# Router logits as eight extra columns of the output projection, and a new order of the first keys and queries

### Which function is being tuned?

```python
x = x + tanh(g_xattn) * xattn(ctx, ctx, layernorm(x))   # 16 heads of 8; out @ wo.T + bo at its end
t = layernorm(x).reshape(-1, 128)
logits = t @ switch_w + switch_b                         # (2048, 8)
prob = softmax(logits); e = argmax(prob)                 # one expert for each row
y = gelu(t @ w1[e] + b1[e]) @ w2[e] + b2[e]
x = x + tanh(g_ffn) * (y * max(prob)).reshape(x.shape)
```

### What was edited?

The logits of a row are `rstd * (x1 - mean) @ switch_w + switch_b`. With `switch_w` less its column means (`sw_c`), the mean drops out, so `x1 @ sw_c` can be had as eight more columns of the projection: `wvo` gets `wvo @ sw_c` beside it, and `x_sb` gets `x @ sw_c` (found from the normed rows, times their deviation `std1`) plus `out_bias @ sw_c`. The residual addition then yields 136 columns, and `route` scales the last eight. The per-sequence transpose, copy and multiplication go; one block of matmuls and three VectorE operations at `b == 2` come. In the prologue the context is one load, the first queries stand ahead of the keys of groups 1 to 3, `switch_w` is loaded earlier, and statistics of groups 2 and 3 move ahead.

```diff
 # loads
-            sp.dma_start(ctx_t[:, 0:J, :], ctx_in[:, 0:J, :]).then_inc(ld_ctx[0], 16)
+            sp.dma_start(ctx_t[:, :, :], ctx_in).then_inc(ld_ctx, 16)
             load_x(1)
+            sp.dma_start(sw_sb[:, :], switch_w).then_inc(ld_router, 16)
...
-            sp.dma_start(ctx_t[:, J:B, :], ctx_in[:, J:B, :]).then_inc(ld_ctx[1], 16)
 # TensorE, prologue
+            pe.wait_ge(ld_router, 16)
+            pe.wait_ge(pad_ready, 1)
+            pe.matmul(M0[:, 0:E], column_mean[:, :], sw_sb[:, :], start=True, stop=True).then_inc(mean_mm, 1)
             pe.wait_ge(wbd_done, 1)
+            pe.wait_ge(ld_ctx, 16)
             keys(0)
             norms(0)
-            keys(1)
             queries(0)
-            keys(2)
-            keys(3)
+            for g in range(1, G):
+                keys(g)
             pe.wait_ge(wog_done, 1)
-            pe.matmul(bank[0][:, 0:D], wbd_v, wo_g[:, :], start=True, stop=True).then_inc(wvo_mm, 1)
+            pe.matmul(M1[:, 0:D], wo_g[:, :], wbd_v, start=True, stop=False, skip_group_check=True)
+            pe.matmul(M1[:, D:2 * D], wbd_v, wo_g[:, :], start=False, stop=True, skip_group_check=True).then_inc(wvo_mm, 1)
 # TensorE, attention
-                pe.matmul(O_PLACE.get(b, M0)[:, 0:D], attn_t[:, b % 2, :], wvo[:, :], start=True, stop=True).then_inc(wo_mm, 1)
-            def norm_transpose(b, k):
-                pe.wait_ge(xn2_done, b + 1)
-                pe.transpose(N_PLACE.get(b, M0)[:, 0:P], rows[:, b, D:2 * D], ident[:, :]).then_inc(x2t_mm, 1)
+                pe.matmul(O_PLACE.get(b, M0)[:, 0:D + E], attn_t[:, b % 2, :], wvo[:, :], start=True, stop=True).then_inc(wo_mm, 1)
+            def router_rows():
+                pe.wait_ge(q_done, G)
+                for g in range(G):
+                    window = sw_pad[:, VROWS - E - g * E:2 * VROWS - E - g * E]
+                    for j in range(J):
+                        pe.matmul(M0[j * VROWS:(j + 1) * VROWS, 0:P], window, xn1_t[:, g, j, :], start=g == 0, stop=g == G - 1,
+                                  skip_group_check=True)
+                pe.transpose(M0[:, P:2 * P], out_bias[:, :], ident[:, :]).then_inc(xs_mm, 1)
+            def router_back():
+                pe.wait_ge(xs_copied, 1)
+                pe.transpose(M0[:, 2 * P:3 * P], xs_t[:, 0, :], ident[:, :])
+                pe.matmul(M0[:, 3 * P:3 * P + E], xs_t[:, 1, :], sw_c, start=False, stop=True, skip_group_check=True)
+                pe.matmul(M0[:, 3 * P + E:3 * P + 2 * E], wvo_t, sw_c, start=False, stop=True,
+                          skip_group_check=True).then_inc(xs_back, 1)
-            def router(b):
-                pe.wait_ge(x2t_done, b + 1)
...
-                pe.matmul(N_PLACE.get(b, M0)[:, 0:E], xn2_t[:, b % 2, :], sw_sb[:, :], start=True, stop=True).then_inc(lg_mm, 1)
 # VectorE, prologue
             stats(1)
+            stats(2)
             round_queries(0)
-            norms(1)
             dve.wait_ge(tanh_done, 1)
             dve.wait_ge(obias_mm, 1)
...
+            norms(1)
 # VectorE, attention
+            def route(b):
+                dve.wait_ge(rstd2_done, b + 1)
...
+                dve.scalar_tensor_tensor(logits[:, b, :], rows[:, b, X1_AT + D:X1_AT + D + E], rstd2[:, b % 2:b % 2 + 1],
+                                         sbias[:, :], ALU.mult, ALU.add).then_inc(lg_done, 1)
                 if 0 <= b - 2 < B:
                     normalise(b - 2)
+                if b == 2:
+                    router_parts()
                 if 0 <= b - 3 < B:
                     norm(b - 3, b - 3)
+                    route(b - 3)
                 if 0 <= b - 2 < B:
                     residual(b - 2, b - 2)
...
-                if 0 <= b - 3 < B:
-                    router_bias(b - 3)
-                    n = group_ending(b - 3)
-                    if n is not None:
-                        group_experts(n)
+                n = group_ending(b - 3)
+                if n is not None:
+                    group_experts(n)
```

More of the change, by code:

```diff
@@ L119, in flamingo_layer @@
     ROW = 2 * D + 2
-    SCALE_AT, TOKEN_AT = 2 * D, 2 * D + 1
+    TOKEN_AT, SCALE_AT, NORM_AT, X1_AT = 0, 1, 2, 2 + D
     PER_BANK = 512 // L
@@ L169, in flamingo_layer @@
         wo_g = sb("wo_g", [P, D])
-        wvo = sb("wvo", [P, D])
+        both = sb("both", [P, 2 * D + E])
+        wvo_t, wvo = both[:, 0:D], both[:, D:2 * D + E]
+        column_mean = sb("column_mean", [P, P])
+        sw_pad = sb("sw_pad", [P, 2 * VROWS - E])
+        sw_c = sw_pad[:, VROWS - E:VROWS]
+        std1 = sb("std1", [P, B])
+        xs_t = sb("xs_t", [P, 2, P])
         bo_bc = sb("bo_bc", [P, D])
@@ L178, in flamingo_layer @@
         b2_bc = sb("b2_bc", [P, E, D])
-        rows = sb("rows", [P, B, ROW])
+        rows = sb("rows", [P, B, ROW + E])
         ctx_t = sb("ctx_t", [P, B, L])
         k_t = sb("k_t", [P, B, L])
-        x_sb = sb("x_sb", [P, B, D])
+        x_sb = sb("x_sb", [P, B, D + E])
         stats1 = sb("stats1", [P, B, 6])
@@ L191, in flamingo_layer @@
         xn1 = w1_sb[:, :, :].rearrange("p e f -> p (e f)")[:, 0:B * D].rearrange("p (b d) -> p b d", b=B)
-        xn1_t = sb("xn1_t", [P, 2, J, P])
+        xn1_t = sb("xn1_t", [P, G, J, P])
         q_t = sb("q_t", [P, B, P])
@@ L278, in flamingo_layer @@
         M0, M1 = bank[6], bank[7]
-        K_BANK = [bank[i] for i in (5, 4, 2, 1)]
+        K_BANK = [bank[i] for i in (5, 4, 5, 3)]
         XT_BANK = [bank[3], M0, M0, M0]
@@ L286, in flamingo_layer @@
         ld_small, ld_misc = sem("ld_small"), sem("ld_misc")
-        ld_ctx, ld_x = [sem(f"ld_ctx{n}") for n in range(2)], [sem(f"ld_x{g}") for g in range(G)]
+        ld_ctx, ld_x = sem("ld_ctx"), [sem(f"ld_x{g}") for g in range(G)]
         ld_v = [sem(f"ld_v{g}") for g in range(G)]
-        ld_router, ld_w2, ld_b1, ld_b2 = sem("ld_router"), sem("ld_w2"), sem("ld_b1"), sem("ld_b2")
+        ld_router, ld_sbias, ld_w2, ld_b1, ld_b2 = sem("ld_router"), sem("ld_sbias"), sem("ld_w2"), sem("ld_b1"), sem("ld_b2")
         passed = sem("passed")
@@ L323, in flamingo_layer @@
             sem("wo_mm"), sem("x1_done"), sem("st2_done"), sem("mv2_done"), sem("safe2_done"), sem("rstd2_done"), sem("xn2_done"))
-        x2t_mm, x2t_done, lg_mm, lg_done = sem("x2t_mm"), sem("x2t_done"), sem("lg_mm"), sem("lg_done")
+        lg_done = sem("lg_done")
+        pad_ready, mean_mm, swc_done = sem("pad_ready"), sem("mean_mm"), sem("swc_done")
+        std1_done, xs_mm, xs_copied, xs_back, xs_done = (
+            sem("std1_done"), sem("xs_mm"), sem("xs_copied"), sem("xs_back"), sem("xs_done"))
         token_set, guard_ready, guarded = sem("token_set"), sem("guard_ready"), sem("guarded")
@@ L356, in rank_place @@
             size = (GROUPS[n][1] - GROUPS[n][0]) * E
-            return M0[:, P:P + size] if n < N_G - 1 else M1[:, 0:size]
-        early_ends, late_ends = M0[:, 2 * P:2 * P + E], M1[:, 2 * P:2 * P + E]
+            return M0[:, 2 * P:2 * P + size] if n < N_G - 1 else M1[:, 0:size]
+        early_ends, late_ends = M0[:, 3 * P:3 * P + E], M1[:, 2 * P:2 * P + E]
         V_PLACE = {B - 1: bank[4]}
         O_PLACE = {B - 1: bank[5]}
-        N_PLACE = {B - 3: bank[3], B - 1: bank[5]}
         def group_ending(s):
@@ L399, in add_out_bias @@
             js = slice(g * J, g * J + J)
-            pool.tensor_tensor(x_sb[:, js, :], x_sb[:, js, :],
+            pool.tensor_tensor(x_sb[:, js, 0:D], x_sb[:, js, 0:D],
                                out_bias[:, :].rearrange("p (a d) -> p a d", a=1).broadcast_to([P, J, D]),
@@ L430, in load_x @@
                 js = slice(g * J, g * J + J)
-                sp.dma_start(x_sb[:, js, :], x[js].rearrange("b s d -> s b d")).then_inc(ld_x[g], 16)
+                sp.dma_start(x_sb[:, js, 0:D], x[js].rearrange("b s d -> s b d")).then_inc(ld_x[g], 16)
             def load_values(g):
@@ L512, in _ @@
                                    fill=0.0, base=rows_each - 1, channel_multiplier=-1).then_inc(const_done, 1)
+            pool.memset(column_mean[:, :], 1.0 / D).then_inc(pad_ready, 1)
+            pool.memset(sw_pad[:, :], 0.0).then_inc(pad_ready, 1)
             pool.memset(shift[:, :, :], 0.0).then_inc(pad_zero, 1)
@@ L544, in _ @@
             build_keys(pool, 1, 1)
+            first_inverse_std(2)
             pool.iota(tile_no[:, :], pattern=[[1, TILES]], base=0, channel_multiplier=0,
@@ L568, in _ @@
             pool.wait_ge(token_set, 1)
+            first_inverse_std(3)
+            pool.wait_ge(rstd1_done, G)
+            pool.tensor_tensor(std1[:, :], safe_var1[:, :], rstd1[:, :], ALU.mult).then_inc(std1_done, 1)
             def count_group(n):
@@ L583, in scatter_row @@
                     out=table, out_offset=bass.IndirectOffsetOnAxis(ap=slot_int[:, b:b + 1], axis=0),
-                    in_=rows[:, b, :], in_offset=None,
+                    in_=rows[:, b, 0:ROW], in_offset=None,
                     bounds_check=E * PART - 1, oob_is_err=False
@@ L761, in attention @@
                     norms(b + 1)
```

(117 more changed lines are left out.)

41 lines of the change are left out of this document (7 added, 34 removed).

### What did one profiled run look like?

The page is one execution under the profiler, slowest core; times in us unless marked ns, Lnnn a source line. Parts: engine busy times, 40 slices in busy tenths (PEclk is TensorE's granted clock), DMA queues, the critical chain, the costliest instruction groups (busy, mean ns, idle before and its releaser), DMA issues.

```text
span 183.7 us, 5511 instructions
## 1 busy us (share of the span) xinstructions
PE 150.6 (82%) x1877; PEld 118.1 (64%) x1878; DVE 119.5 (65%) x404; ACT 81.1 (44%) x237; POOL 96.4 (52%) x185
## 2 busy tenths in 40 slices
PE   7559772999999999899999976635898999999920
PEld 2235441587777777677767765314897999999920
DVE  3704998067777897688888858667067666776420
ACT  5127542355444554564445340101864565565600
POOL 7790467018633468853788424875024545545550
PEclk9999997599999999999999999555599999999996
DMA  5299999891000001100011100118654343330000
GB/s 138 81 383 420 371 285 297 153 358 40 4 0 4 4 4 58 59 2 4 29 46 49 58 4 0 58 52 237 204 161 120 86 114 83 87 115 20 30 8 0
DMA packets 12826, 19.40 MB, mean 106 GB/s; under 512 B 2161, under 2 KB 8564, under 8 KB 12800
## 3 DMA queue, kind: packets, MB, share of 16 engines
q1 hardware_dynamic: 11296, 15.90, 28.5%
q0 software_dynamic: 1504, 3.17, 4.9%
HBM read 14.84 MB, written 4.68 MB: 106 GB/s over the span
## 4 chain that ended last, share of the span: by engine, by line
PE 49%; DVE 22%; POOL 8%; DMA 6%; issue 6%; SPq 4%; ACT 3%; DVEq 0%; POOLq 0%
PE ps_t L1076 11%; PE ps_t L1063 6%; PE ps L966 6%; PE ps_e L1063 5%; PE ps_t L896 5%; DVE shift L1171 4%; DMA ctx_t<-in_ctx_t 4%; DVE rden L1180 3%; PE ps L848 3%; POOL row_table L582 2%; DVE w_sb L1138 2%; DMA w_tile<-in_L_ffn_w 2%; PE ps_e L880 2%; PE ps L921 2%; PE ps_t L907 2%
## 5 line engine op out<-in xcount | busy, mean ns | idle before, releaser
L677 POOL DMA_INDIRECT out_rows<-res,tok x23 | 22.4, 976 | 29.1 <-DVE res L1397 28.1
L420 POOL TENSOR_TENSOR k_bd<-k_t,halfmask 128x512 f32<-128x512 f32 (+1 forms) x32 | 22.4, 722 | 25.3 <-PE ps_t L907 24.2
L750 ACT ACTIVATE probs<-ps_t 128x512 f32<-128x512 f32 (+1 forms) x48 | 23.3, 531 | 9.3 <-PE ps_t L907 9.3
L1076 PE MATMUL ps_t<-w_sb,hid 128*128 x184 | 25.1, 280 | 0.6 <-ACT hid L805 0.5
L1076 PEld LDWEIGHTS ps_t<-w_sb,hid 128*128 128x128 f32 x184 | 22.8, 195 | 1.3 <-issue 1.3
L896 PE MATMUL ps_t<-q_t,k_bd 64*128 64x128 f32 (+1 forms) x320 | 22.1, 280 | 1.5 <-ACT probs L750 1.5
L896 PEld LDWEIGHTS ps_t<-q_t,k_bd 64*128 64x128 f32 (+1 forms) x320 | 18.8, 183 | 4.5 <-issue 2.6
L582 POOL DMA_INDIRECT row_table<-rows,slot_int x16 | 16.6, 1040 | 5.7 <-issue 5.7
L1171 DVE TENSOR_REDUCE shift<-ps_e 128x12 bf16<-128x924 f32 x16 | 17.8, 1109 | 0.8 <-DMA sbias<-in_L_ffn_switch_b 0.6
L805 ACT ACTIVATE hid<-ps_e,b_sb 128x128 f32<-128x128 f32 x48 | 13.7, 367 | 7.7 <-PE ps_e L1063 7.3
L805 ACT ACTIVATE hid<-ps_t,b_sb 128x128 f32<-128x128 f32 x44 | 12.5, 367 | 9.0 <-PE ps_t L1063 8.2
(11 more groups left out here) (198 smaller groups left out, 281.7 us busy)
## 6 DMA issues: line engine op xcount, KB each, us to landing
v_cols<-in_ctx_v SPq DMA_DIRECT2D x4, 960.0 KB, 10.0
gat<-row_table SPq DMA_DIRECT2D x23, 129.0 KB, 2.1
w_sb<-in_L_ffn_w SPq DMA_DIRECT2D x1, 2048.0 KB, 9.4
w_tile<-in_L_ffn_w SPq DMA_DIRECT2D x5, 256.0 KB, 3.4
row_table<-guard SPq DMA_DIRECT2D x1, 1032.0 KB, 11.5
x_sb<-in_x SPq DMA_DIRECT2D x4, 256.0 KB, 5.4
b_bc<-in_L_ffn_b SPq DMA_DIRECT2D x1, 512.0 KB, 6.8
ctx_t<-in_ctx_t SPq DMA_DIRECT2D x1, 462.0 KB, 6.7
```

The source lines that it names most:

```text
L420: last = nc.gpsimd.tensor_tensor(k_bd[:, k % 2, part].rearrange("p (h l) -> p h l", h=HH), src[:, :, keys], mask[:, :, keys], ALU.mult)
L677: pool.indirect_dma_start(out=out, out_offset=bass.IndirectOffsetOnAxis(ap=tok[:, t:t + 1].bitcast(U32), axis=0), in_=res[t % RING][:, :], ...
L750: act.activation(probs[0:rows_used, b % 2, c0 * P:c1 * P], bank[3 + n][0:rows_used, 0:(c1 - c0) * P], ACT.Exp, scale=SCALE).then_inc(exp_d ...
L1076: last = pe.matmul(bank[4 + t % 2][:, 0:D], hid[:, t % 2, c, :], w2_sb[:, bass.ds(e, 1), c, :].rearrange("p a d -> p (a d)"), start=(c == ...
```

### What were the times without the change?

| | us |
|---|---|
| median of 3 runs (lowest to highest) | 187.03 (186.21 to 188.25) |
| the profiled execution: its time, its span | 185.46, 183.7 |
| TensorE matmul busy | 150.6 (82%) |
| VectorE busy | 119.5 (65%) |
| GpSimd busy | 96.4 (52%) |
| ScalarE busy | 81.1 (44%) |

### What did the forecast say?

The prediction took TensorE as the limit early in the loop, with VectorE nearly as full late. Its terms, -3.6 - 1.0 + 2.0 - 0.4 = -3.0 us, gave 184.0 us, range 180.5 to 187.3.

### What happened to the run time?

Slower: a run takes 0.77% more time than it did.

| | before | after |
|---|---|---|
| median of 20 runs (lowest to highest), us | 186.96 (185.68 to 191.40) | 188.90 (187.11 to 191.08) |
| ratio after to before, 95% interval | | 1.0077 (1.0046 to 1.0109) |
| the profiled execution: its time, its span, us | 185.46, 183.7 | 188.92, 187.2 |
| TensorE matmul, VectorE, ScalarE, GpSimd busy, us | 150.6, 119.5, 81.1, 96.4 | 145.4, 120.5, 79.3, 97.2 |

The kernel became 0.8% slower, by the medians 1.0%.

A forecast was written before the change was run, and what follows sets the result against it.

The forecast's parts named there:

- The removed router work: Attention loop: transpose and router matmul leave TensorE in each sequence; 0.3 us gained for twelve sequences, 3.6 us.
- The block: Sequence 2 of the loop: 16 double matmuls about 1.1 us; with transposes, copy and VectorE's wait about 2.0 us added, once.
- The new order of the prologue: Prologue: first queries start perhaps 2 us earlier, but first row maxima stand behind output bias and second norms; 1.0 us gained.
- After the loop: Between loop and tiles: GpSimd's scatters and the first experts' loads set the start of the tiles; 0.4 us gained.
- The way to the other side that it named: VectorE limits the whole loop, giving 1 us; block and prologue loads cost 4 us: 190 us; chance of slower 0.13.

### Why was the prediction wrong?

The prediction was 184.0 us, 3 us faster; the change measured 1.0077 times the time before, about 1.4 us slower (1.9 by the medians). **The main cause: the block that is added once, at sequence 2, costs 2.9 us, which is nearly all of the 3.1 us that the removed router work returns over the whole loop; and TensorE, which now had less to do, ran stretches of the loop at half clock in two of three traced executions, at a cost of 2.4 us.** The first half is shown by a run that left the block out alone: the loop took 63.35 us, against 66.44 before and 66.2 to 66.4 with the block and a full clock. It is seen in place, too: sequence 2 took 7.15 to 7.23 us with the block at full clock, and 4.30 without it. The kernel without the block took 0.978 times the time before. Of the second half, the cost is shown: the loop of the change took 68.65 us in both traces in which the clock fell between 43 and 81 us, and 66.44 in one in which it did not; with dummy matmuls in the loop it took 66.25 and 66.19, and no fall came. That the lighter load brings the falls is argued from this: on one chip the mean granted clock was 0.892 over ten executions of the change, 0.908 over 21 of the kernel before and 0.914 over ten of the old loop with the new prologue; on another it was 0.904 over ten with dummy matmuls in the loop and 0.903 over 13 of the kernel before. In time, the dummies in the loop brought the kernel from 1.010 to 0.997 times the time before by the medians.

In the forecast's own terms: -3.6 - 1.0 + 2.0 - 0.4 was to give -3.0 us. The removed work gave -3.1, the block cost 2.9, and nothing was found at either end. That is -0.2 us. The rest up to the measured 1.4 to 1.9 us fits the clock, which the sum left out, though a small loss in the prologue is not excluded.

- **The removed router work, "0.3 us for twelve sequences: 3.6 us".** The mechanism was right and the size nearly so, 3.1 us. The forecast that nearly 0.6 us a sequence goes where TensorE is the limit was borne out: 4.94 us a sequence became 4.30 between sequences 3 and 7, worth 2.6 us. After that VectorE is taken to set the pace: its work is unchanged (18.78 us against 18.87 in the window from 80 to 101.6 us), and eight sequences gave 0.5 us.
- **The block, "about 2.0 us, once".** Mis-sized: it measured 2.9 us. The 32 small matmuls took 1.08 us, as estimated. The transposes and matmuls that bring the result back, another 1.0 us together, and the 0.94 us in which TensorE awaits VectorE were lumped together at 0.9 and counted too low.
- **The missing step.** The sum took every matmul at full clock. The page before already showed that the clock falls when TensorE idles: in its seventh slice TensorE was busy for two tenths, and the clock's digits there and in the next slice are 7 and 5. With the router work gone, TensorE was busy for 1.06 of 2.00 us beside the block and 0.80 of 2.00 at 74 us, and 24 sum matmuls behind the block then took 1.53 us instead of 0.84. The Trainium skill, "TensorE: Matmul & The Clock Gate", Part 1, says that the clock is gated down by default, that activity releases the gate, and that the watch on activity runs free of the kernel's start, so that the moment of the rise differs from run to run. The traces agree, and show the same of the fall: of three executions of the changed loop without dummies two fell near 43 and near 78 us, and one at 109 us instead; the two traces of the old loop show no fall between 42 and 110 us.
- **The new order of the prologue, "so I count 1.0 us".** No gain was found. With the new prologue alone the time was 1.004 times that before (0.999 to 1.009), which leaves room for a loss of up to 1.7 us. The first queries began 1.5 us earlier, but the first row maxima at 18.35 us against 18.11, for they waited for the output bias and the second norms, as was foreseen. The query groups 1 to 3 then pass from VectorE to TensorE to ScalarE in turn, as they did before. Sequence 2 began at 37.5 us in the one trace of the kernel before, in which the clock was at half for 6.8 us of the first 40. With the new prologue it began at 37.0 and 37.4 us in two traces with 3.4 us at half clock, at 37.9 and 38.2 in two with 6.8, and at 38.7, 39.0 and 39.8 in three with 10.2 us and more. So at like half clock the new order began it 0.4 to 0.7 us later, which so few traces only suggest.
- **After the loop, "there I count 0.4 us".** Not found. GpSimd's last inverse deviation came 13.2 us after the scores of sequence 15, before and after (117.09 less 103.94, 118.88 less 105.67). From those scores to the end of the span the kernel before took 79.8 us and the change 81.5, but the kernel with the old loop and the new prologue, whose tail is the old one, 82.6: so differences of this size come without the change, and none is shown to be its own.
- **The way to the other side that it named** had the block and the loads cost 4 us, and the loop give 1 us. The block did undo the gain, but at a loop gain of 3.1 us.

Open: how much the clock costs on average. On the chip that ran both kernels side by side the mean granted clock fell from 0.908 to 0.892, which over some 187 us is about 6 us more at half clock. An estimate from this is at most 3 us, as half clock costs half of such a stretch where TensorE has work, and less where it has none. By the medians the dummies in the loop take 1.3% off the time, and one untouched execution of the changed loop kept its clock up to 109 us. Dummies between the loop and the tiles brought the clock back at 133 us, where it came back at about 139 and 136 in two traces of the change. Counted from the first tile, the fourth came 1.6 us earlier than in the first of these traces, but TensorE then waited 0.80 us for the rows of the sixth, and no saving is shown in the time.

### What carries over to other kernels?

Work that is done once, so that a step can be dropped from every iteration, is priced where it stands in the chain, with both of the waits it makes; here one block of 2.9 us ate the saving of sixteen sequences, most of which VectorE would not have let through anyway. When work is taken from an engine whose clock depends on its activity, look in the page for places where it was just busy enough, and price the matmuls behind them at half clock as well. Short dummy matmuls where that engine waits are a cheap test of it, if several executions are traced or their mean clocks compared: the falls come and go between executions of the same kernel.

### What did the runs show of the hardware?

The clock fell behind windows in which TensorE was only partly idle: busy for 1.06 of 2.00 us, and down from 43 to 47 us. The same load did not always bring it down: in the second trace of the change TensorE was busy for 1.24 of 2.00 us at the same place and 0.97 at 74 us, and without the block for 0.78 at 72 us, and the clock stayed up. Eight dummy matmuls of 256 columns, 1.03 us in place of a wait of 0.94, went with a full clock there in both traces that had them; without them it stayed up in one trace of three. The four in each later sequence did not lengthen the loop (66.25 and 66.19 us, against 66.44 without dummies and without a fall). In the prologue TensorE stands idle for 3.5 us before it transposes the last normed rows, and between 24 and 40 us the clock was at half for 3.4 us in one execution and for 10.2 in another with the same code up to there.
